# Wide attention: scores for the maxima three heads further ahead, rounding one pair earlier, and the band's mask added by products

**Profiler page.** How to read it: one execution, slowest core, us unless ns; L and a number is a source line. 1 busy time by engine, 2 the same in 40 slices (tenths; PEclk the granted TensorE clock), 3 DMA queues, 4 the chain that set the end, 5 groups by cost and what they waited for, 6 DMA issues and landing times. The chain is left out here.

```text
span 2873.3 us, 55107 instructions
## 1 busy us (share of the span) xinstructions
PE 2247.8 (78%) x19084; PEld 1596.6 (56%) x19084; DVE 1850.9 (64%) x5654; ACT 1165.6 (41%) x2616; POOL 896.5 (31%) x1488
## 2 busy tenths in 40 slices
PE   4777658888888885599986999478888888549886
PEld 3666535555555553599975777334444444425553
DVE  4999956766666666655543666467777777415345
ACT  1222224444444443222224666246565655313222
POOL 3555622222222121466660000212222222143522
PEclk9888769999999897799997999779999999669998
DMA  3000042333223330000003000343333433022434
GB/s 106 1 1 0 1 114 74 85 79 81 74 74 85 78 82 4 1 2 2 2 16 130 2 2 1 109 93 101 92 102 93 102 92 86 7 83 76 145 119 155
DMA packets 252306, 183.17 MB, mean 64 GB/s; under 512 B 29056, under 2 KB 246304, under 8 KB 251264
## 3 DMA queue, kind: packets, MB, share of 16 engines
q1 hardware_dynamic: 240416, 156.52, 20.6%
q0 software_dynamic: 7456, 18.92, 1.8%
q10 hardware_dynamic: 4160, 4.19, 0.5%
HBM read 94.47 MB, written 83.51 MB: 62 GB/s over the span
## 5 line engine op out<-in xcount | busy, mean ns | idle before, releaser
L747 ACT ACTIVATE xattn_pr<-ps 128x384 f32<-128x384 f32 (+1 forms) x1024 | 536.6, 543 | 467.5 <-PE ps L491 281.8
L488 PE MATMUL ps<-xattn_qp,xattn_kp 128*128 128x192 bf16 (+1 forms) x2048 | 428.8, 270 | 93.6 <-DMA xattn_qp<-xattn_mrow 92.7
L475 PE MATMUL ps<-xattn_kp,xattn_qp 96*128 96x192 bf16 (+1 forms) x2048 | 386.7, 272 | 78.3 <-DVE xattn_mx L621 32.9
L621 DVE TENSOR_REDUCE xattn_mx<-ps 128x2 f32<-128x512 f32 x512 | 335.7, 677 | 154.1 <-PE ps L475 148.2
L506 PE MATMUL ps<-xattn_pr,xattn_vs 128*32 128x256 f32 (+1 forms) x4096 | 318.6, 384 | 19.9 <-ACT xattn_o L752 19.8
L617 DVE CUSTOM_DVE_ANT_0 xattn_masked<-ps,xattn_band 128x192 bf16<-128x192 f32 x1024 | 325.2, 354 | 8.4 <-issue 5.8
L488 PEld LDWEIGHTS ps<-xattn_qp,xattn_kp 128*128 128x128 bf16 x2048 | 189.5, 100 | 242.8 <-DMA xattn_qp<-xattn_mrow 120.2
L475 PEld LDWEIGHTS ps<-xattn_kp,xattn_qp 96*128 96x128 bf16 x2048 | 189.2, 102 | 133.6 <-DVE xattn_mx L621 54.7
L491 PE MATMUL ps<-xattn_band,xattn_ident 128*128 128x192 bf16 x1024 | 225.6, 259 | 0.0
L978 PE MATMUL ps<-ffn_parts,gate_up_t 128*128 128x128 bf16 x3072 | 194.4, 221 | 2.1 <-DVE ffn_parts L1096 2.1
L978 PEld LDWEIGHTS ps<-ffn_parts,gate_up_t 128*128 128x128 bf16 x3072 | 184.2, 98 | 16.3 <-DVE ffn_parts L1096 2.5
(11 more groups left out here) (304 smaller groups left out, 4736.7 us busy)
## 6 DMA issues: line engine op xcount, KB each, us to landing
xattn_rows<-xattn_parts SPq DMA_DIRECT2D x128, 192.0 KB, 2.1
xattn_qp<-xattn_rows SPq DMA_DIRECT2D x256, 96.0 KB, 2.9
xattn_kp<-xattn_rows SPq DMA_DIRECT2D x256, 96.0 KB, 3.2
xattn_rows<-xattn_parts SPq DMA_DIRECT2D x128, 128.0 KB, 2.1
moe_rows_in<-region_zero SPq DMA_DIRECT2D x6, 1677.0 KB, 7.3
moe_xb<-moe_rows_in SPq DMA_DIRECT2D x78, 129.0 KB, 2.1
xattn_rows<-xattn_parts SPq DMA_DIRECT2D x128, 64.0 KB, 1.8
moe_row<-moe_rows_out SPq DMA_DIRECT2D x16, 512.0 KB, 8.3
```

The source lines that it names most:

```text
L475: mm = nc.tensor.matmul(ps[:, BANK_S + j % RING, mt * D:mt * D + width], qp[u][s][0:R_MAX, h, mt * P:(mt + 1) * P], kp[u][s][0:R_MAX, h, l ...
L488: mm = nc.tensor.matmul(out, kp[u][s][:, h, nt * P:(nt + 1) * P], qp[u][s][:, h, lo:lo + width], start=True, stop=not banded)
L621: ins = nc.vector.tensor_reduce(mx[s][:, h * NT:(h + 1) * NT], ps[:, BANK_S + j % RING, :].rearrange("p (m n) -> p m n", m=NT), AX.X, ALU.max)
L747: nc.scalar.activation(out, src, ACT.Exp, scale=HD ** -0.5).then_inc(exped, 1)
```

**Starting point.**

- time, median of 3 runs: 2892.37 us (2889.06 to 2894.8)
- profiled execution, its time and span: 2875.17 us, 2873.3 us
- PE busy: 2247.8 us (78%)
- VectorE (DVE) busy: 1850.9 us (64%)
- ScalarE (ACT) busy: 1165.6 us (41%)
- GpSimd (POOL) busy: 896.5 us (31%)
- banded stage, from one pair's statistics (L200) to the next's, mean of 12: 22.4 us
- plain stage, the same, mean of 14: 17.8 us
- banded stage, 420 to 920 us: PE busy in each 100 us, granted clock: 79.9 to 85.5 us, 0.95
- plain stage, 1960 to 2360 us: the same: 84.2 to 86.5 us, 0.97 to 1.00

**Computes.**

```python
def _L0_xattn_ref(mask, encodings, w_in, b_in, w_out, b_out, w_ct, b_ct, local_size):   # local_size 64, H = 8
    x = jnp.transpose(mask, (0, 2, 1))             # 256 channels attend to each other
    qkv = x @ w_in.T + b_in
    ...
    scores = jnp.einsum('bqhd,bkhd->bhqk', q, k) / jnp.sqrt(jnp.asarray(d, q.dtype))
    band = jnp.abs(idx[:, None] - idx[None, :]) <= local_size
    scores = jnp.where(band[None, None], scores, neg)
    attn = jax.nn.softmax(scores, axis=-1)
    o = jnp.einsum('bhqk,bkhd->bqhd', attn, v).reshape(n, t, e)
    o = o @ w_out.T + b_out
    y = jax.nn.relu(jnp.transpose(o, (0, 2, 1))) * encodings
    return jnp.einsum('nit,io->not', y, w_ct) + b_ct[None, :, None]

def _L1_xattn_ref(q, k, v):                        # no mask; k = v = the context
    qk = jnp.einsum('bdm,bdn->bmn', qh, kh) * scale
    sm = jax.nn.softmax(qk, axis=-1)
    return jnp.einsum('bmn,bcn->bcm', sm, vh).reshape(b, c, m)

x = x + _L0_xattn_ref(_layernorm(x, axis=-1), ctx_2048, ..., 64)
...
x = x + _L1_xattn_ref(_layernorm(x, axis=-1), ctx_2048, ctx_2048)
```

**Modification.** In both stages the scores for the maxima run `LEAD` = 3 heads further ahead: step p makes those of head j + 3 of pair p + 1, so its last three steps begin pair p + 2. Normalising, projecting, rounding and the left-overs are those of pair p + 3 in step p (before: p + 2), with a third pair in the prologue; storing and placing stay at p + 2. The points in the step where maxima are split, turned and kept, where values are made, and the waits that guard the shared buffers move with it. In the banded stage the mask is no longer added by VectorE in two fused add-and-maximum passes per head, each with its own accumulator, and a memset; TensorE adds it with two products of the identity by the mask per head, and VectorE takes one plain maximum over both halves of the head, as it does in the plain stage.

```diff
--- before.py
+++ after.py
@@ -319,6 +319,8 @@
     NHS = S2 * HW
     width = WIN if banded else D
     RING = 2
+
+    LEAD = 3
     QUAD = 4
     QUADS = NHS // QUAD
     COLS = P // QUAD
@@ -364,8 +366,6 @@
         on = sb("on", [P, D])
         if banded:
             band16 = sb("band16", [P, NT, WIN], BF16)
-            masked = sb("masked", [P, NT, WIN], BF16)
-            tick = sb("tick", [P, 1])
             gate = sb("gate", [P, D])
             y = sb("y", [P, D])
         fin = Finish(core, name, ctx)
@@ -410,6 +410,9 @@
 
 
                     sp.wait_ge(left_over, 2 * (p + 1))
+                    for s in range(S2):
+                        if p >= 2:
+                            sp.wait_ge(placed[u][s], by_parity(p - 2, u, 64))
                     at = 0
                     for part, n in Q_ROWS:
                         src = parts[:, 0, part, :].rearrange("p (a d) -> p a d", a=1).broadcast_to([P, n, D])
@@ -437,11 +440,12 @@
                     sp.dma_start(rows, mrow[s][:]).then_inc(rows_in[u][s], 16)
 
                 def step(p, u, first, last):
-                    if not banded and there(p + 2):
-                        load_context(p + 2, u)
                     place_maxima(p, u, 1)
                     if there(p + 2):
                         store(p + 2, u)
+                    if not banded and there(p + 3):
+                        load_context(p + 3, 1 - u)
+                    if there(p + 2):
                         place(p + 2, u, 0)
                     if not last:
                         place_maxima(p + 1, 1 - u, 0)
@@ -458,6 +462,8 @@
                     store(p, p)
                     for s in range(S2):
                         place(p, p, s)
+                if not banded:
+                    load_context(2, 0)
                 place_maxima(0, 0, 0)
                 over(sp, PAIRS, step)
 
@@ -472,8 +478,11 @@
                     wait(pe, maxed, idx(p, j) - RING + 1)
                     for mt in range(NT):
                         lo = mt * BAND if banded else 0
-                        mm = nc.tensor.matmul(ps[:, BANK_S + j % RING, mt * D:mt * D + width], qp[u][s][0:R_MAX, h, mt * P:(mt + 1) * P],
-                                              kp[u][s][0:R_MAX, h, lo:lo + width], start=True, stop=True)
+                        out = ps[:, BANK_S + j % RING, mt * D:mt * D + width]
+                        mm = nc.tensor.matmul(out, qp[u][s][0:R_MAX, h, mt * P:(mt + 1) * P],
+                                              kp[u][s][0:R_MAX, h, lo:lo + width], start=True, stop=not banded)
+                        if banded:
+                            mm = nc.tensor.matmul(out, ident16[:], band16[:, mt, :], start=False, stop=True)
                     mm.then_inc(scores, 1)
 
                 def make_scores_t(p, u, j):
@@ -519,18 +528,16 @@
 
                 def project(p, u):
                     pe.wait_ge(normed, p + 1)
-                    wait(pe, vo_ready, p - 1)
                     wait(pe, qk_ready, p)
-                    wait(pe, max_kept, run(p - 1, 0))
+                    wait(pe, max_kept, run(p - 2, 0) + 1)
                     nc.tensor.matmul(ps[:, BANK_PREP, 0:D], w["q"], xn[u][:], start=True, stop=True)
                     nc.tensor.matmul(ps[:, BANK_PREP, D:2 * D], w["k"], xn[u][:], start=True, stop=True).then_inc(projected, 1)
 
                 def make_values(p, u):
-                    if not banded:
-                        wait(pe, max_kept, run(p, 0))
+                    wait(pe, max_kept, run(p, 0))
                     if banded:
-
-                        pe.wait_ge(qk_ready, p + 2 if there(p + 1) else p + 1)
+                        if p == 0:
+                            pe.wait_ge(qk_ready, 2)
                         for nt in range(NT):
                             mm = nc.tensor.matmul(ps[:, BANK_PREP, nt * P:(nt + 1) * P], xn[u][:, nt * P:(nt + 1) * P], w["v"],
                                                   start=True, stop=True)
@@ -546,6 +553,8 @@
                     wait(pe, max_kept, run(p, s))
                     if s == 0:
                         pe.wait_ge(vo_ready, p + 1)
+                    elif banded and there(p + 2):
+                        pe.wait_ge(qk_ready, p + 3)
                     nc.tensor.transpose(ps[:, BANK_PREP, 0:P // 2].bitcast(BF16), mparts[:], ident16[:]).then_inc(max_turned, 1)
 
                 def gate_product(p):
@@ -562,26 +571,27 @@
                         ahead = next_head(p, u, j + RING)
                         if there(ahead[0]):
                             make_scores_t(*ahead)
-                        if not last:
-                            make_scores(p + 1, 1 - u, j)
+                        ahead = next_head(p + 1, 1 - u, j + LEAD)
+                        if there(ahead[0]):
+                            make_scores(*ahead)
                         if j % 2 == 1 and j > 1:
                             multiply(p, u, (j - 3) // 2)
                         elif j == 1 and not first:
                             multiply(p - 1, 1 - u, TURNS - 1)
                         if j == 4 and not first:
                             align(p - 1)
-                        if j == 1:
+                        if j == 0:
                             turn_maxima(p, 1)
-                        if banded and j == 2 and there(p + 2):
-                            project(p + 2, u)
+                        if not last and j == 3:
+                            make_values(p + 1, 1 - u)
+                        if not last and j == 8:
+                            turn_maxima(p + 1, 0)
+                        if banded and j == 10 and there(p + 3):
+                            project(p + 3, 1 - u)
                         if banded and not first and j == 10:
                             gate_product(p - 1)
-                        if not last and j == 5:
-                            make_values(p + 1, 1 - u)
                         if banded and not first and j == 13:
                             out_product(p - 1)
-                        if not last and j == 9:
-                            turn_maxima(p + 1, 0)
                 if banded:
                     project(0, 0)
                     project(1, 1)
@@ -591,6 +601,10 @@
                     make_scores(0, 0, j)
                     if j == 9:
                         turn_maxima(0, 0)
+                if banded:
+                    project(2, 0)
+                for j in range(LEAD):
+                    make_scores(1, 1, j)
                 for j in range(RING):
                     make_scores_t(0, 0, j)
                 over(pe, PAIRS, step)
@@ -607,19 +621,9 @@
                     s, h = divmod(j, HW)
                     if h == 0:
                         wait(v, max_parts, nth(run(p - 1, s), 4, 4))
-                    if banded:
-                        wait(v, maxed, idx(p, j))
                     v.wait_ge(scores, idx(p, j) + 1)
-                    if banded:
-
-                        nc.vector.memset(tick[:], 0.0)
-                        for mt in range(NT):
-                            ins = nc.vector.tensor_tensor_reduce(
-                                out=masked[:, mt, :], in0=ps[:, BANK_S + j % RING, mt * D:mt * D + WIN], in1=band16[:, mt, :],
-                                scale=1.0, scalar=-BIG, op0=ALU.add, op1=ALU.max, accum_out=mx[s][:, h * NT + mt:h * NT + mt + 1])
-                    else:
-                        ins = nc.vector.tensor_reduce(mx[s][:, h * NT:(h + 1) * NT], ps[:, BANK_S + j % RING, :].rearrange("p (m n) -> p m n", m=NT),
-                                                      AX.X, ALU.max)
+                    of = ps[:, BANK_S + j % RING, :].rearrange("p (m n) -> p m n", m=NT)[:, :, 0:width]
+                    ins = nc.vector.tensor_reduce(mx[s][:, h * NT:(h + 1) * NT], of, AX.X, ALU.max)
                     ins.then_inc(maxed, 1)
 
                 def normalise_q(p, u):
@@ -680,14 +684,15 @@
 
                 def step(p, u, first, last):
                     for j in range(NHS):
-                        if not last:
-                            maxima(p + 1, j)
-                        if j == 0 and there(p + 2):
-                            normalise_q(p + 2, u)
-                        if j in (5, 6) and not first:
-                            reciprocal_sums(p - 1, j - 5)
-                        if j == 7 and not last:
+                        ahead = next_head(p + 1, 1 - u, j + LEAD)
+                        if there(ahead[0]):
+                            maxima(ahead[0], ahead[2])
+                        if j == 4 and not last:
                             values(p + 1, 1 - u)
+                        if j == (5 if banded else 3) and there(p + 3):
+                            normalise_q(p + 3, 1 - u)
+                        if j in (6, 7) and not first:
+                            reciprocal_sums(p - 1, j - 6)
                         if j == 8 and not first:
```

(34 more changed lines are left out.)

**Estimate beforehand.** The prediction took TensorE (PE) to set the pace in both wide-attention stages. Gains of 32 us banded and 29 us plain, less 1 us for longer prologues, made 60 us: 2832 us, range 2785 to 2882.

**After the run.** Faster: a run takes 3.8% less time than it did.

The changed kernel takes 2783.96 us (median, 2782.93 to 2784.4) against 2893.59 us before: the ratio is 0.9619 (95% interval 0.9601 to 0.9638), or 110 us less.

A forecast was written before the change was run, and what follows sets the result against it.

The forecast's parts named there:

- Most of the waits for the rows and for GpSimd's split should go: Wide-attention stages: earlier rounding and maxima remove most of TensorE's 2.2 and 0.8 us per banded pair, 1.0 us per plain pair.
- The fear that the split would wait behind the left-overs: Banded stage: the split of the second half's maxima queues behind GpSimd's left-overs and may still hold TensorE; 1.0 us kept.
- the banded 1.4 us: Net gain per banded pair: 4.1 us removed less 2.7 us added for mask products.
- The slow clock behind each wait: TensorE runs slower after waiting for the maxima's DMA: 1.1 us per banded pair, some 0.3 us per plain pair.
- Two mask products per head cost 2.7 us per pair: Banded stage, TensorE: 32 added products per pair at 0.085 us each, charged in full.
- the sum: Per banded pair 4.1 us less 2.7 us, 1.0 us kept; per plain pair 0.9 of 1.3 us kept; together 60 us.
- VectorE isn't the limit: Banded stage: VectorE loses its memset and second masked pass, for which the forecast counted no gain.
- The plain stage was forecast at 29 us: Plain stage: of 1.3 us per pair from waits and clock, 0.9 us kept, 29 us in all.

**Why the prediction was right in its cause and too small in its size.**

The main cause of the measured gain: before, the DMA that brings the first maxima of the next pair beside its queries stood in SyncE's queue behind the placement of another pair, which waited for that pair's store to land, and the store went out late because it waits for the rounding and its left-overs. TensorE, which sets the pace in both stages, waited for those maxima 2.2 us per banded pair and then ran at a lower clock. With that one DMA issued ahead of the placements in the old kernel, and nothing else changed, the time fell from 2890 to 2796 us; the whole change gives 2784 us.

- "Most of the waits for the rows and for GpSimd's split should go": right. In 600 us of the banded stage they fell from 59.2 and 22.0 us to none and 0.2 us. The reason given was a queue that holds placements and a store that wait for the rounding. The queue and the placements are right; the store itself wasn't in the way. With the rows issued ahead of the placements alone, the store still waited 192 us in 600 for the left-overs, and TensorE's wait for the rows was down to 0.3 us. The fear that the split would wait behind the left-overs, for which the banded 1.4 us were cut to 1.0 us, did not come true.
- The slow clock behind each wait, estimated at 1.1 us per banded pair: borne out. The granted clock went from 0.94 to 1.00 in the banded stage. With the new order and the mask still on VectorE, that is with the same work, TensorE's busy time per pair fell from 18.7 to 17.7 us.
- "Two mask products per head cost 2.7 us per pair", charged in full: this is the step that failed. They add 2.1 us to TensorE's busy time, but only 0.37 us to the pair (19.62 us with the mask on VectorE, 19.99 us with it on TensorE), or 11 us of banded stage and about 12 us of the whole, against 86 us in the sum. In the old order they cost 4 us of the stage, and the whole kernel took 2895 us (ratio 1.0014).
- What the sum put at nothing is the other side of that exchange. "VectorE isn't the limit" is right of the changed kernel, where TensorE has no wait for maxima in 600 us of the banded stage. But before, TensorE waited for VectorE's maxima 18.4 us in 600, or 0.7 us per pair, and with the new order and the two masked passes of before it was idle for 1.9 us per pair, of which 1.0 us was waiting for maxima (32.1 us in 600). With the mask on TensorE that idle time is gone, and the products stand in its place.
- The same idle time is why the order alone freed less than forecast: the pair fell from 22.4 to 19.62 us, 2.8 us, where the sum had 4.1 us. The two errors, 1.3 us too much freed and 2.3 us too much charged, leave 2.4 us per pair instead of 1.4 us, of which the forecast kept 1.0 us. That is 75 us for the banded stage instead of 32 us.
- The plain stage was forecast at 29 us, 0.9 us per pair, and gave 31 us (620.7 to 590.1 us). The size came out, though the figure of 17.8 us per pair hides where it lies. About 16 us come from four pairs of before that took 20.8 to 22.2 us and take 17.2 us in the changed kernel, 9 us from the 24 pairs between them (17.6 us on average before), and the rest mainly from the last pairs. In three of the four long pairs the rows of the maxima were issued 2.8 to 3.1 us after they were ready, against 0.8 us in most others.
- The change is one whole, though its parts differ in worth. The earlier rounding with the mask products, without the lead and at the old heads, takes 2800 us; the three heads of lead on top bring 21 us of banded stage, since GpSimd's split no longer holds TensorE, and nothing in the plain stage. The lead with the mask products but without the earlier rounding takes 3021 us: TensorE then waits 3.5 us per banded pair for placed keys and queries. The earlier rounding and the new points at which maxima are turned, without the lead, take 2966 us: TensorE then waits 2.7 us per pair for the split (71.4 us in 26 pairs). With the rows issued ahead of the placements and nothing else changed, the banded stage is as short as after the whole change (676.6 against 676.5 us), and only the plain stage is 13 us longer.

Left open: what the earlier rounding alone brings with the mask on VectorE was not run, and neither was the changed kernel with only one of its two stages changed. Why every eighth pair or so of the old plain stage takes longer isn't shown beyond the late rows.

**What to carry to other kernels.**

Look at the queue's own waits before moving work between engines. A small DMA on the critical path that stands behind a DMA which waits for something else pays for that wait in every round of the loop, and here one exchanged issue brought 93 of the 110 us of a change of some hundred lines. When work moves from one engine to the one that sets the pace, price both sides of the move: what it adds there, and the waits for the other engine that it takes away. The products added 2.1 us of work per pair, and 1.7 us of it stood where TensorE had been idle. When scores or other producers run further ahead, everything that they read has to move ahead by as much, or the wait only changes its name.

**What the runs showed of the hardware.**

In these runs TensorE's lost clock went with the long waits, and not with the sum of the idle time. With DMA waits of up to 4.2 us, 59.2 us in all, 100 us of idle time in 600 went with a granted clock of 0.94, that is with parts of the stretch at 1.2 GHz. In the kernel without the lead, TensorE was idle for 75 us in 600, its longest wait for the split 1.6 us, and the clock stayed at 1.00, 2.4 GHz. With only the mask moved to TensorE in the old order, it was idle for just 59 us in 600, but waited for the rows up to 4.3 us at a time, and the clock was 0.98. The Trainium skill, "TensorE: Matmul & The Clock Gate", Part 1, describes the throttled clock as the default that activity releases; the trace of the kernel before agrees: right behind a wait of 2.6 us two products took 0.30 us, and 0.17 us some 5 us later.

Two products per head hardly lengthened a stretch where TensorE counted as 83% busy (756.1 against 751.6 us of stage): here the busy share didn't say what added work costs, not even on the engine that sets the pace.
